# The mask of the first cross attention, added by TensorE instead of VectorE

## What was changed

The mask no longer goes through VectorE. PE multiplies the identity with the mask (broadcast over 4 heads) into each bank first, with `start=True`, and the scores are added to it with `start=False`. Banks 1 and 0 get their mask before the query product, bank 2 right after it, and bank 3 between the scores of quarters 2 and 3. The query product moves from bank 1 to bank 3 and waits until the values have been copied out of there. Two places for hums after it are gone in this block. A padded key gets -1e30 instead of four times -3e38. PE waits for the mask where VectorE did. TURNS and HUMS are new for the whole kernel: the hums used are 50 and 30 in the two streams, where they were 57 and 36.

```diff
+PADDED = -1.0e30
-    "L0_xattn": merged(dict(xs_ready=1), LNT, STEPS, END, CROSS, dict(s_mask=4)),
+    "L0_xattn": merged(dict(xs_ready=1), LNT, STEPS, END, CROSS),
...
-TURNS = [[0, 6, 1, 1, 2, 1, 5, 2, 1, 6, 1, 1, 1, 3, 2, 1, 2, 1, 1, 5, 2, 1, 4, 3, 2, 5, 5, 4, 1, 4, 1, 1, 2, 1, 2, 1, 1,
+TURNS = [[3, 6, 1, 1, 4, 3, 1, 6, 1, 1, 1, 1, 1, 1, 4, 8, 2, 4, 2, 1, 5, 4, 4, 1, 1, 1, 3, 8, 2, 1, 1, 2, 3, 1, 7, 1, 2,
...
-HUMS = ['00000100001000000011011001111010100010110000000100001011111100100000101001110000000000011100000000000000000001000110110111111000100000000001000000010100000000001100111000000100000000000000000100010110000',
+HUMS = ['000010000011000000000000000000000010000000000001101101101000011000110100010000000000000010010000000010100000001100111101111000000000001000000000001110000000001011100000100001001001000000011001110100100',
...
-            return nc.tensor.matmul(z.bank[t][:, 0:4 * c.nk], queries[rs, :], z.kTx[rs, :, 0:c.nk], start=True,
-                                    stop=not c.window)
+            return nc.tensor.matmul(z.bank[t][:, 0:4 * c.nk], queries[rs, :], z.kTx[rs, :, 0:c.nk],
+                                    start=not c.mask, stop=not c.window)
+
+        def mask_pe(z, c, t):
+
+            nc.tensor.matmul(z.bank[t][:, 0:4 * c.nk], ident, z.cmask.unsqueeze(1).broadcast_to([128, 4, c.nk]), start=True,
+                             stop=False)
...
             for t in range(QUARTERS):
+                if c.mask and t == 3:
+                    mask_pe(z, c, t)
                 ins = score_pe(z, c, t)
...
                     dve.wait_ge(*at("s_psum", t + 1))
-                    if c.mask:
-                        nc.vector.tensor_tensor(scores(t), scores(t), z.cmask.unsqueeze(1).broadcast_to([128, 4, SC]),
-                                                ALU.add).then_inc(z.sem["s_mask"], 1)
-                        yield
-                        dve.wait_ge(*at("s_mask", t + 1))
                     nc.vector.tensor_reduce(z.smx[:, t, :], scores(t), AX.X, ALU.max).then_inc(z.sem["s_max"], 1)
...
                 yield from hums(z, 1, 2)
+                if c.mask:
+                    pe.wait_ge(mask_set, 2)
+                    mask_pe(z, c, 1)
+                    yield
+                    pe.wait_ge(*at("k_ready", HQ))
+                    mask_pe(z, c, 0)
+                    yield
...
             elif c.cross:
-                nc.tensor.matmul(z.bank[1][:, 0:S], w(c.pre + "_wq"), z.xnT, start=True,
+                if c.mask:
+                    pe.wait_ge(*at("v_ready", 1))
+                nc.tensor.matmul(z.bank[3 if c.mask else 1][:, 0:S], w(c.pre + "_wq"), z.xnT, start=True,
                                  stop=True).then_inc(z.sem["q_psum"], 1)
                 yield
-                yield from hums(z, 2, 2)
+                if c.mask:
+                    mask_pe(z, c, 2)
+                    yield
+                else:
+                    yield from hums(z, 2, 2)
...
-                nc.scalar.activation(z.qT, z.bank[1][:, 0:S], ACT.Identity, bias=col(c.pre + "_bq")).then_inc(z.sem["q_ready"], 1)
+                nc.scalar.activation(z.qT, z.bank[3 if c.mask else 1][:, 0:S], ACT.Identity, bias=col(c.pre + "_bq")).then_inc(z.sem["q_ready"], 1)
...
             if name == "L0_xattn":
-                dve.wait_ge(mask_set, 2)
...
-                nc.gpsimd.tensor_scalar(masks, pad_flags, -3.0e38, 4.0, ALU.mult, ALU.mult).then_inc(mask_set, 1)
+                nc.gpsimd.tensor_scalar(masks, pad_flags, PADDED, None, ALU.mult).then_inc(mask_set, 1)
```

More of the change, by code:

```diff
@@ L178 @@
 V_BIAS = ["L0x", "L1a", "L1x", "L2a"]
-TURNS = [[0, 6, 1, 1, 2, 1, 5, 2, 1, 6, 1, 1, 1, 3, 2, 1, 2, 1, 1, 5, 2, 1, 4, 3, 2, 5, 5, 4, 1, 4, 1, 1, 2, 1, 2, 1, 1,
[20 rows of a table removed]
-HUMS = ['00000100001000000011011001111010100010110000000100001011111100100000101001110000000000011100000000000000000001000110110111111000100000000001000000010100000000001100111000000100000000000000000100010110000',
-        '00000100000000100010010100000000000000000000001011001101001000000000010001000000000000000000000000000000000000000000001000000000011010000000000000001000001100001001000111001011001010000000000001100101010']
+TURNS = [[3, 6, 1, 1, 4, 3, 1, 6, 1, 1, 1, 1, 1, 1, 4, 8, 2, 4, 2, 1, 5, 4, 4, 1, 1, 1, 3, 8, 2, 1, 1, 2, 3, 1, 7, 1, 2,
[19 rows of a table added]
+HUMS = ['000010000011000000000000000000000010000000000001101101101000011000110100010000000000000010010000000010100000001100111101111000000000001000000000001110000000001011100000100001001001000000011001110100100',
+        '000000100000001000001111000000000000000000000000100000001000000000000000010010000000000000000000000000100000000100010000000011001010000000000000000001000001001110000010000111000000000000100100110000000']
 HUM_START = 8
```

## The program it belongs to

```python
def _L0_xattn_ref(query, key, value, attn_mask, key_padding_mask, Wq, bq, Wk, bk, Wv, bv, Wout, bout):
    ...                                  # B=16, T=128, S=77, 16 heads of 8
    q = (query @ Wq.T + bq).reshape(B, T, H, D).transpose(0, 2, 1, 3)
    k = (key @ Wk.T + bk).reshape(B, S, H, D).transpose(0, 2, 1, 3)
    v = (value @ Wv.T + bv).reshape(B, S, H, D).transpose(0, 2, 1, 3)
    scores = jnp.einsum('bhtd,bhsd->bhts', q, k) * SCALE
    scores = scores + attn_mask[None, None, :, :]
    scores = jnp.where(key_padding_mask[:, None, None, :], -jnp.inf, scores)
    weights = jax.nn.softmax(scores, axis=-1)
    attn_out = jnp.einsum('bhts,bhsd->bhtd', weights, v)
    ...
    return attn_out @ Wout.T + bout

x = x + _L0_xattn_ref(_layernorm(x, axis=-1), ctx_1024, ctx_1024, mask_SxS2_ff0, mask_BxS2_bf0, ...)
x = x + _L0_ffn_ref(...)                 # a mixture of 8 experts, hidden 512
```

## The kernel as it stood

| | |
|---|---|
| time, median of 3 (us) | 245.08 (244.78 to 245.12) |
| the profiled execution's own time (us) | 244.96 |
| its span on the slowest core (us) | 243.2 (cores: 242.3 to 243.2) |
| PE (matmul) busy | 229.8 us, 95%, 2169 instructions |
| DVE (VectorE) busy | 162.4 us, 67% |
| ACT (ScalarE) busy | 140.3 us, 58% |
| POOL (GpSimd) busy | 39.6 us, 16% |
| mean granted TensorE clock, cores 0 to 7 | 1.0, 0.999, 1.0, 0.993, 1.0, 1.0, 1.0, 1.0 |

### Profiler output for the unedited kernel

How to read it: one execution, slowest core, us unless ns; L and a number is a source line. 1 busy time by engine, 2 the same in 40 slices (tenths; PEclk the granted TensorE clock), 3 DMA queues, 4 the chain that set the end, 5 groups by cost and what they waited for, 6 DMA issues and landing times.

```text
span 243.2 us, 5749 instructions; the slowest of 8 cores (242.3 to 243.2 us)
## 1 busy us (share of the span) xinstructions
PE 229.8 (95%) x2169; PEld 175.6 (72%) x2169; DVE 162.4 (67%) x538; ACT 140.3 (58%) x402; POOL 39.6 (16%) x92
## 2 busy tenths in 40 slices
PE   7989899999999999799999999889999998989996
PEld 3456467899999985475787645546887874759995
DVE  5275996656876658977853456988599245667555
ACT  3555573678878925786845334856258565326331
POOL 3063500000000011003013231001434320110000
PEclk9999999999999999999999999899999999999999
DMA  6999999600000029200000000000000000000000
GB/s 135 331 304 334 324 312 332 224 0 0 3 1 4 0 65 375 81 3 3 3 4 0 3 0 0 0 3 0 4 0 3 0 3 0 1 0 4 0 3 22
DMA packets 3921, 17.52 MB, mean 72 GB/s; under 512 B 563, under 2 KB 1459, under 8 KB 3126
## 3 DMA queue, kind: packets, MB, share of 16 engines
q1 hardware_dynamic: 3894, 17.16, 21.9%
HBM read 17.02 MB, written 0.13 MB: 71 GB/s over the span
## 4 chain that ended last, share of the span: by engine, by line
PE 67%; DVE 18%; ACT 4%; issue 4%; DMA 3%; POOL 2%; SPq 1%; DVEq 0%; ACTq 0%; POOLq 0%
PE ps L960 9%; PE ps L934 9%; PE ps L961 9%; PE ps L548 5%; PE ps L540 4%; DVE smx L619 4%; DVE p L623 3%; PE ps L430 3%; DMA small<-in_small 3%; PE ps L442 2%; PE ps L1419 2%; PE ps L506 2%; POOL rstd L411 2%; PE ps L1407 2%; PE ps L1172 1%
## 5 line engine op out<-in xcount | busy, mean ns | idle before, releaser
L411 POOL TENSOR_TENSOR rstd<-mv,neghalf 128x1 f32<-128x1 f32 x34 | 18.7, 551 | 146.5 <-DVE mv L407 140.7
L960 PE MATMUL ps<-xnT,w_all 128*128 128x128 f32 x192 | 37.9, 279 | 0.0
L961 PE MATMUL ps<-xnT,w_all 128*128 128x128 f32 x192 | 37.1, 275 | 0.0
L934 PE MATMUL ps<-w_all,hT 128*128 128x128 f32 x192 | 30.2, 276 | 0.0
L960 PEld LDWEIGHTS ps<-xnT,w_all 128*128 128x128 f32 x192 | 29.2, 192 | 0.9 <-issue 0.4
L961 PEld LDWEIGHTS ps<-xnT,w_all 128*128 128x128 f32 x192 | 29.1, 192 | 0.0
L1000 ACT ACTIVATE sg<-ps,gate_half 128x128 f32<-128x128 f32 x64 | 24.1, 377 | 8.6 <-PE ps L961 8.1
L430 PE MATMUL ps<-zeros_bf 128*128 128x512 bf16 x93 | 28.5, 382 | 0.0
L934 PEld LDWEIGHTS ps<-w_all,hT 128*128 128x128 f32 x192 | 25.6, 192 | 0.4 <-DVE acc L1105 0.4
L1058 DVE SCALAR_TENSOR_TENSOR hT<-sg,val 128x128 f32<-128x128 f32 x64 | 16.8, 287 | 11.3 <-ACT val L1001 11.0
L1001 ACT ACTIVATE val<-ps,cols 128x128 f32<-128x128 f32 x64 | 24.2, 379 | 0.0
(11 more groups left out here) (307 smaller groups left out, 432.4 us busy)
## 6 DMA issues: line engine op xcount, KB each, us to landing
w_all<-in_w SPq DMA_DIRECT2D x4, 1536.0 KB, 17.9
w_all<-in_w SPq DMA_DIRECT2D x1, 3076.0 KB, 11.0
w_all<-in_w SPq DMA_DIRECT2D x1, 2048.0 KB, 30.3
w_all<-in_w SPq DMA_DIRECT2D x5, 256.0 KB, 22.8
w_all<-in_w SPq DMA_DIRECT2D x1, 768.0 KB, 27.8
w_all<-in_w SPq DMA_DIRECT2D x1, 512.0 KB, 6.4
wide_bias<-in_wide_bias SPq DMA_DIRECT2D x1, 384.0 KB, 7.0
wt<-in_qw SPq DMA_DIRECT2D x1, 384.0 KB, 23.1
```

The source lines that it names most:

```text
L411: nc.gpsimd.tensor_tensor(z.rstd, z.mv[:, 1:2], neghalf[:, :], ALU.pow).then_inc(z.sem["rstd"], 1)
L934: ins = nc.tensor.matmul(z.bank[3][:, 0:D], z.hT[:, e % 2, b, :], m.weights(i, "out"), start=(b == 0), stop=(b == m.nb - 1))
L960: nc.tensor.matmul(gate_ps, m.weights(j, "gate"), z.xnT, start=True, stop=True)
L961: nc.tensor.matmul(value_ps, m.weights(j, "value"), z.xnT, start=True, stop=True).then_inc(z.sem["f_psum"], 1)
```

## Expected

The prediction took DVE as the bound in the first cross attention, with PE behind it: 3.3 us of mask additions leave, 0.9 is lost to PE and ACT, so 245.1 - 2.4 = 242.7 us, range 241.2 to 244.6.

## Timing with the edit

Slower: a run takes 0.62% more time than it did.

The changed kernel takes 246.00 us (median of 19 runs, lowest 245.56), the kernel before 245.02: ratio 1.0062, 95% interval 1.0035 to 1.0088, so slower. (Both kernels have some runs about 2.3 us longer in which one or two cores show a mean clock of 0.979, here 6 of 19 runs after and 1 of 19 before, but 7 of 23 before in a later set; they pull the ratio above that of the medians, 1.0040.)

What follows compares the result with a forecast made beforehand.

Steps and rivals of the forecast that it cites:

- DVE sets when the experts can start: First cross attention, 24 to 36 us: DVE, busy 11.04 of 12 us, sets the experts' start; PE passes an earlier start on.
- The term of 8 x 0.41 = 3.3 us: First cross attention: eight mask additions leave DVE, each worth about 0.41 us in the chain of waits, 3.3 us in all.
- The price of a product, 0.53 us: First cross attention: each of PE's eight mask products of 308 columns was estimated at 0.53 us, 4.2 us in all.
- 4.2 us of products against 3.3 us of hums that "can give way", net 0.9: PE, first cross attention: eight products add 4.2 us, 15 hums of 0.22 us can yield 3.3, about 0.9 us more work.
- ScalarE as the next limit, with 0.9 us for it and PE: First cross attention: ACT becomes the next limit along with PE; 0.9 us of the 3.3 is lost to them.
- The rival: First cross attention: masks delay scores by up to 4.2 us, PE's clock falls with fewer hums, 247 us; chance of slower 0.11.
- The new order elsewhere, given nothing: Outside the first cross attention: the new order moves no required work, so it got no gain or loss, only width.

## Review

### Why the prediction was wrong

The forecast was 242.7 us, 2.4 us faster; the kernel takes 246.0, 0.98 us slower by the medians. **The main cause: the mask was moved from VectorE to PE, which was nearly full itself, so the relief was small and the added work dear.** From the first stream's entry into the first cross attention to the second stream's end of it, the kernel before takes 21.64 us; with the mask left out, in the same order, 20.54; with it on PE, in the new order, 22.56. Relieving VectorE is worth 1.10 us; PE's part, together with the new order made for it, costs 2.02 on top: 0.92 us lost, nearly all of the result. PE had 1.52 us without work in the 21.64, and its busy time rose by 2.20 us (20.12 to 22.32). With the mask on PE in the old order, where only the mask's own steps were moved, PE was busy all the time from the entry to the first stream's end (19.89 of 19.89 us) and the stretch took 24.33 us.

1. **"DVE sets when the experts can start" was half true.** VectorE had no gap while it added masks (11.04 of 12 us busy from 24 to 36 us), but PE was close behind, which the prediction did not weigh: 10.80 of the same 12 us. From the second stream's scores to the first stream's end it was busy 8.15 of 8.63 us, with next to no hums in that (0.07 us).

2. **The term of 8 x 0.41 = 3.3 us for the additions leaving the chain was sized too high.** The durations were right: the eight stand in the chain with 3.27 us. But the chain lists how long each step took in it, not what remains once it is gone. With the additions left out and nothing added, the stretch became 1.10 us shorter (243.93 us in all, ratio 0.9950, 0.9916 to 0.9983), and from the second stream's scores to the first stream's end PE was then busy 7.64 of 7.64 us, with no gap left to close.

3. **The price of a product, 0.53 us, was right (0.52 measured).** Not foreseen was what the fourth product does, which stands between the third and the fourth score: four scores in one go took 0.80 us, while three, a mask product and the fourth took 2.15. That is 0.80 us a stream beyond the product (0.52) and the scores in one go (0.83 to the next start). It costs PE time, yet putting the product ahead of all four scores is no cure: the stretch was then 0.63 us longer, 23.19, as the split lets VectorE begin on three finished scores while PE goes on.

4. **The step that failed most: 4.2 us of products against 3.3 us of hums that "can give way", net 0.9.** Three of the 15 hums stood ahead of the stretch. Of the twelve in it (ten of them ahead of the second stream's scores) eleven gave way: 2.4 us at 0.22 each, and not 3.3. PE's busy time in the stretch rose by 2.20 us and not by 0.9, and 2.4 us less time was to hold it: one cannot do that to an engine that is busy 20.12 of 21.64 us. In the changed kernel it is busy 22.32 of 22.55 us; the second stream's scores start 10.29 us after the entry instead of 8.56, and VectorE, relieved, idles 2.8 us for them. About 1.0 us of this delay of 1.73 is two groups of transpositions that the new order puts ahead of the scores and that are missing behind them. Two trials bear out that PE's work costs time: the same products in bf16 made the stretch 0.71 us shorter (21.85), and in the old order, with the mask on PE, nine hums switched off (2.0 us of PE) gave 0.97 us (24.33 to 23.36).

5. **ScalarE as the next limit, with 0.9 us for it and PE, was wrong.** It waits 4.2 us for VectorE ahead of its exponentials after the change (3.0 before), and is busy 12.43 of the 22.55 us.

6. **The rival was right in direction and in its core, but not in its place or all its price.** It had the masks delay the scores by up to 4.2 us, and 247 us. The first stream's scores are delayed by 0.2 us only (3.87 us after the entry instead of 3.67), for its masks fill waits: with no mask products in the new order, its first transposition started 6.57 us after the entry as in the changed kernel. The delay hits the second stream. The clock did not fall in this block: it is at 1.00 in the changed kernel.

7. **The new order elsewhere, given nothing, was rightly left out:** from the block's end to the end of the last mixture the cores need 197.48 us against 197.40. In the block the new order helps: with the mask on PE the old order needed 24.33 us, or 23.36 with hums switched off, against 22.56.

Settled by runs: the relief (1.10), PE's added part and the new order together (2.02), that shorter products win part of it back (0.71), that in the old order the mask on PE loses with all hums (24.33) and with nine fewer (23.36), and that the product ahead of all four scores is no better. Open is how the remaining 1.31 us between 21.85 and 20.54 divide among the short products, the splits and the new order. With bf16 products the second stream's scores still start 9.94 us after the entry, 1.38 later than before, while PE idles 1.56 us ahead of them. Two things in the new order could hold the second stream back, a reading of the trace that no run isolates: its keys are evicted on ScalarE behind the first stream's first exponential (starting 6.6 us after the entry, 5.0 before), and three groups of transpositions instead of one stand ahead of its scores. The keys before (core 2, entry at 21.73) and after (core 5, entry at 21.41):

```profile
26.74 1.34 ACT L708 ACTIVATE masked<-ps,kb,consts 128x77 f32<-128x77 f32 x4 [1.52 <-PE ps L700]
```

```profile
27.98 1.34 ACT L723 ACTIVATE masked<-ps,kb,consts 128x77 f32<-128x77 f32 x4
```

The Trainium skill ("Perfetto Trace Analysis", Optimization Strategy) says that the most-contended engine can change over a kernel's regimes. This trace agrees: before, VectorE was ahead of PE by little from 24 to 36 us (busy 11.04 and 10.80 us), and PE was far ahead from 42 to 90 us (47.95 and 31.89). After the change PE leads in the first of these too, 11.91 against 8.09.

### What to carry to other kernels

Before moving work from the engine in the chain to another, split the stretch at the waits and read the other engine's busy time in each part, without its filler. What it lacks to full is a first measure of the gain and no exact bound: here PE lacked 0.5 us of 8.63 in the second part, and that part shrank by 1.0 when VectorE was relieved, since PE's busy time itself fell once its work stood closer together. A step's length in the chain is an upper bound of what its removal gives; leaving the step out in a trial run shows the real ceiling (1.10 instead of 3.3 us) before any replacement is built. Filler on PE counts as room only where it stands, and only as far as the clock does not need it.

### What the hardware showed that I had not expected

- **One product among 32-row products costs much more than its length.** The four scores use 32 rows each and take 0.80 us together; the fourth alone, behind a product of 128 rows, takes 0.71 us to the next start (26.72 to 27.43). The mask product ahead of it takes 0.72 us to the next start (26.00 to 26.72), beside its like 0.52. PE's weight loads show 0.42 or 0.44 us without a releaser at each change between the two kinds (changed kernel, core 2):

```profile
26.03 0.34 PEld L506 LDWEIGHTS ps<-masked,qT 32*128 32x128 f32 x6 [0.44 <-issue]
26.79 0.30 PEld L511 LDWEIGHTS ps<-cmask,consts 128*128 128x128 f32 x2 [0.42 <-issue]
27.50 0.29 PEld L506 LDWEIGHTS ps<-masked,qT 32*128 32x128 f32 x2 [0.42 <-issue]
28.21 0.30 PEld L715 LDWEIGHTS ps<-ctxT,w_all 128*128 128x128 f32 x2 [0.42 <-issue]
```

  The Trainium skill ("TensorEngine Tiling (Array Packing)", Key Properties) says that changing the tiling mode, and not just the tile, drains TensorE. The trace agrees in direction: 0.2 us more for a mask product that stands ahead of such a change.

- **Less work on PE made the kernel slower.** With the mask products left out, in the new order, it took 250.11 us instead of 246.0. On core 0, the slowest, PE was busy 3.96 of the first 6.26 us after the entry, its granted clock then fell from 2.4 to 1.2 GHz, and the stretch took 26.57 us instead of 22.56; on the other seven cores the clock fell for a shorter time, and it took 22.21 to 23.11. The Trainium skill ("TensorE: Matmul & The Clock Gate", What's actually happening) has it that the throttled state is the default and activity lifts it. The trace agrees in direction: the clock fell after PE had idled, and stayed at 1.00 in this block in the changed kernel, where PE was busy 22.32 of 22.55 us. With the mask products in bf16, which left PE 1.56 us without work in the first part, it fell in the block on five of eight cores, to a mean of 0.57 to 0.61 from 28 to 32 us.
